# A transformer layer on eight cores: the encoding's steps in another common order, an early flag, and the last normalisations on ScalarE

### Which function is being tuned?

```python
x = _layernorm(x + attn(x, qkvw, qkvb, ow, ob))        # 32 heads of 16, 100 tokens, width 512
x = _layernorm(x + xattn(x, ctx, wq, wk, wv, wo, ln_w)) # rmsnorm(x), 32 query heads, 8 key heads, 1444 keys
x = _layernorm(x + ffn(x, gate, up, down))              # int32 weights with scales, silu(gate) * up, 1792 wide

def _rmsnorm(x, w):
    return x * rsqrt(mean(x * x) + EPS) * w
```

### Which lines change?

The program that made the list of steps is replaced by the list itself, with the same steps in another order. The flag is read from SBUF into registers during `attend`, behind its computation, and no longer at the start of `feed_forward`. The last layer norm is applied by ScalarE as scale and bias, for which GpSimd computes one more column per batch (`shift`); VectorE applied it before. In `attend`, the turn of the normed rows stands at step 8 behind a batch's last part and no longer at step 7.

```diff
@@ -162,134 +162,49 @@
-TAIL = (1, 2, 3, 3, 2)
+ENCODING = """
+inputs.0 weights.0.0 inputs.1 weights.0.1 weights.1 split.0 keys.0 keys.1 ctx_weights split.1 keys.2 split.2 queries.0
+keys.3 queries.1 weights.2 queries.2 queries.3 values.0 values.1 scores.0.0 split.3 ctx.0 ctx_values.0 split.4
+values.2 values.3 ctx.1 exp.0.0.0 turn.0.0.0 ctx_values.1 ctx.2 ctx_values.2 split.5 split.6 turn.0.0.1 exp.0.0.1
+ctx.3 ctx_values.3 split.7 split.8 turn.0.0.2 weigh.0.0.0 weigh.0.0.1 turn.0.0.3 weigh.0.0.2 ctx_read.0 ctx.4
...
+split.23 turn.1.1.3 ctx.19 ctx_read.4 ctx_values.19 weigh.1.1.2 split.24 weigh.1.1.3 rms.0 split.25 tokens.1.0 ctx.20
+ctx_values.20 normed_turned.0 tokens.1.1 ctx.21 weights.4 ctx_values.21 tokens_turned.1 split.26 ctx_turned.4
+scores.2.0 ctx.22 early_keys ctx_values.22 project.1 early_queries.0 ctx.23 ctx_values.23 exp.2.0.0 turn.2.0.0
...
+split.32 ctx_values.28 turn.2.1.0 early_queries.3 ctx.29 weigh.2.1.0 ctx_values.29 ctx.30 turn.2.1.1 split.33
+turn.2.1.2 ctx_values.30 load_queries weigh.2.1.1 split.34 rms.1 ctx_turned.6 turn.2.1.3 weigh.2.1.2 ctx.31
+ctx_values.31 weigh.2.1.3 normed_turned.1 tokens.2.0 ctx_read.7 tokens.2.1 ctx.32 ctx_values.32 split.35
...
+exp.3.1.0 max.10 ctx.39 ctx_values.39 split.43 max.11 ctx_read.9 turn.3.1.0 turn.3.1.1 max.12 split.44 max.13 ctx.40
+ctx_values.40 max.14 turn.3.1.2 weigh.3.1.0 weigh.3.1.1 exp.3.1.1 turn.3.1.3 rms.2 split.45 ctx.41 max.15 split.46
+ctx_values.41 ctx.42 max.16 weigh.3.1.2 next_keys weigh.3.1.3 ctx_values.42 ctx_turned.9 max.17 normed_turned.2
+ctx_read.10 ctx.43 max.18 max.19 tokens.3.0 ctx_values.43 tokens.3.1 max.20 tokens_turned.3 split.47 ctx.44
+ctx_values.44 max.21 max.22 max.23 max.24 ctx_turned.10 max.25 max.26 max.27 max.28 project.3 ctx.45 ctx_values.45
+ctx.46 max.29 max.30 ctx_values.46 max.31 max.32 max.33 norm.3 max.34 ctx_read.11 max.35 ctx.47 ctx_values.47 max.36
+ctx_turned.11 rms.3 normed_turned.3 max.37 max.38 query_parts.0 max.39 turn_maxima.0 query_parts.1 query_parts.2
+query_parts.3 max.40 max.41 max.42 max.43 max.44 max.45 max.46 max.47
+"""
 def encode_schedule():
-    steps = [("inputs", 0), ("weights", 0, 0), ("inputs", 1), ("weights", 0, 1), ("weights", 1)]
...
-    return steps
+    words = [word.split(".") for word in ENCODING.split()]
+    return [(word[0], *[int(n) for n in word[1:]]) for word in words]
@@ -1223,7 +1138,7 @@
             return parts
-        AFTER = {2: "o_turned", 4: "proj", 6: "norm", 7: "x2_turned"}
+        AFTER = {2: "o_turned", 4: "proj", 6: "norm", 8: "x2_turned"}
         NO_BANK = ("norm", "low", "flag")
         IN_CHAIN = {"out": 3, "o_turned": 5, "proj": 6, "norm": 6, "x2_turned": 3}
         last = [("out", PARTS - 1)] + [(kind, BATCH - 1) for kind in AFTER.values()]
@@ -1234,6 +1149,11 @@
         def loads(n, slots):
             return n // slots + (n % slots > 0)
+
+        def load_flag(engine, name):
+
+            engine.wait_ge(low_flag_done, 1)
+            flags[name] = engine.value_load(low_flag[0:1, 0:1], min_val=0, max_val=1)
         def load_piece(queue, i):
             kind, at, src = PIECES[i]
@@ -1303,6 +1223,7 @@
                     sp.dma_start(size_scratch, size_col[:, :]).then_inc(size_out, 16)
                     sp.wait_ge(size_out, 16)
                     sp.dma_start(size_row[:, :], size_scratch.rearrange("p one -> one p")).then_inc(size_in, 16)
+                    load_flag(sp, "sp")
         @block.tensor
         def _(pe):
@@ -1416,6 +1337,8 @@
                     values(s - 1)
                 for kind, at in parts[3]:
                     fill[kind](at)
+                if s == FLAG_AT + 1:
+                    load_flag(pe, "pe")
             for kind, at in last:
                 fill[kind](at)
                 occupy(nc, ps_st[:, 0, 0, 0:UW], wo_h[:, 0, 0:P], wo_h[:, 0, 0:UW], IN_CHAIN[kind])
@@ -1554,6 +1477,8 @@
             for kind, at in in_turn:
                 read[kind](at)
+                if kind == "flag":
+                    load_flag(dve, "dve")
         @block.gpsimd
         def _(pool):
@@ -1604,7 +1529,7 @@
                 if before_piece(b) == len(PIECES):
                     deviation(b)
-def feed_forward(nc, y, late_h, hid, x2, x2T_h, x2T_l, gate_h, up_h, low_flag, gate_in, gscale, up_in, uscale, down_in, dscale, y_out):
+def feed_forward(nc, y, late_h, hid, x2, x2T_h, x2T_l, gate_h, up_h, flags, gate_in, gscale, up_in, uscale, down_in, dscale, y_out):
@@ -1645,6 +1570,7 @@
         mv = sb("mv", [SEQ, BATCH, 2], F32)
         ve = sb("ve", [SEQ, BATCH], F32)
         rstd = sb("rstd", [SEQ, BATCH], F32)
+        shift = sb("shift", [SEQ, BATCH], F32)
         minus_half = sb("minus_half", [SEQ, 1], F32)
         eps = sb("eps", [SEQ, 1], F32)
@@ -1673,6 +1599,7 @@
         ve_done = sem("ve_done")
         const_done = sem("const_done")
         rstd_done = sem("rstd_done")
+        shift_done = sem("shift_done")
         out_done = sem("out_done")
         out_sent = sem("out_sent")
@@ -1694,8 +1621,6 @@
         KINDS = ("gate", "up", "down")
         sources = dict(zip(KINDS, (gate_in, up_in, down_in)))
-        def no_low(engine):
-            return engine.value_load(low_flag[0:1, 0:1], min_val=0, max_val=1) == 0
         block = ctx.enter_context(nc.Block())
@@ -1712,7 +1637,7 @@
             for n in range(STAGES):
                 load_weights(n)
             sp.dma_start(ds[:, :], dscale.partition_broadcast(SEQ)).then_inc(ds_in, 16)
-            with sp.If(no_low(sp)):
+            with sp.If(flags["sp"] == 0):
                 for n in range(STAGES, len(WEIGHTS)):
                     load_weights(n)
             with sp.Else():
@@ -1776,7 +1701,7 @@
                         outputs(tile - 1)
             occupy(nc, ps_y[:, 0, :], x2T_h[:, 0, 0:P], gate_h[:, 0, :], 12)
-            with pe.If(no_low(pe)):
+            with pe.If(flags["pe"] == 0):
                 tiles(False)
             with pe.Else():
                 tiles(True)
@@ -1795,6 +1720,9 @@
                 nc.scalar.activation(act_g[:, tile % 2, :], ps_g[:, tile % 2, 0:TOK], ACT.Silu, scale=gs[:, tile:tile + 1]).then_inc(g_act, 1)
                 for n in made_ready_after(tile):
                     make_ready(n)
+            for b in range(BATCH):
+                act.wait_ge(shift_done, b + 1)
+                nc.scalar.activation(y[:, b, :], y[:, b, :], ACT.Identity, scale=rstd[:, b:b + 1], bias=shift[:, b:b + 1]).then_inc(out_done, 1)
         @block.vector
         def _(dve):
@@ -1829,24 +1757,18 @@
                 dve.wait_ge(stats_done, b + 1)
                 nc.vector.bn_aggr(mv[:, b, :], stats[:, b, :]).then_inc(mv_done, 1)
-            def norm(b):
-                dve.wait_ge(rstd_done, b + 1)
-                nc.vector.tensor_scalar(y[:, b, :], y[:, b, :], mv[:, b, 0:1], rstd[:, b:b + 1], ALU.subtract, ALU.mult).then_inc(out_done, 1)
-
             dve.wait_ge(scale_in, 32)
-            with dve.If(no_low(dve)):
+            with dve.If(flags["dve"] == 0):
                 tiles(False)
             with dve.Else():
                 tiles(True)
             dve.wait_ge(ds_in, 16)
-            for b in range(BATCH + 2):
+            for b in range(BATCH + 1):
                 if b < BATCH:
                     dve.wait_ge(y_full, b + 1)
                     nc.vector.tensor_tensor(y[:, b, :], ps_y[0:SEQ, b, :], ds[:, :], ALU.mult).then_inc(y_scaled, 1)
                 if 0 <= b - 1 < BATCH:
                     statistics(b - 1)
-                if b >= 2:
-                    norm(b - 2)
         @block.gpsimd
         def _(pool):
@@ -1862,6 +1784,8 @@
                     nc.gpsimd.tensor_tensor(ve[:, b - 1:b], mv[:, b - 1, 1:2], eps[:, :], ALU.add).then_inc(ve_done, 1)
                     pool.wait_ge(ve_done, b)
                     nc.gpsimd.tensor_tensor(rstd[:, b - 1:b], ve[:, b - 1:b], minus_half[:, :], ALU.pow).then_inc(rstd_done, 1)
+                    pool.wait_ge(rstd_done, b)
+                    nc.gpsimd.tensor_scalar(shift[:, b - 1:b], mv[:, b - 1, 0:1], rstd[:, b - 1:b], -1.0, ALU.mult, ALU.mult).then_inc(shift_done, 1)
 def program(nc, x, xT, ctxT, wqkv, bqk, bv, wout, bout, wqT, lnw, wkvT, head_mask, wo, gate, gscale, up, uscale, down, dscale, y):
@@ -1914,8 +1838,9 @@
         gate_h = sb("gate_h", [P, EARLY, HID], F32R)
         up_h = sb("up_h", [P, EARLY, HID], F32R)
         low_flag = sb("low_flag", [1, 1], I32)
-        attend(nc, vaug, pmax, prest, kst0, kst1, qst0, qrest0, qparts, kparts, x1, wo, gate, up, down, low, x2, x2T_h, x2T_l, gate_h, up_h, low_flag, q_sent)
-        feed_forward(nc, y_sb, late_h, hid, x2, x2T_h, x2T_l, gate_h, up_h, low_flag, gate, gscale, up, uscale, down, dscale, y)
+        flags = {}
+        attend(nc, vaug, pmax, prest, kst0, kst1, qst0, qrest0, qparts, kparts, x1, wo, gate, up, down, low, x2, x2T_h, x2T_l, gate_h, up_h, low_flag, q_sent, flags)
```

(30 more changed lines are left out.)

### Where does the old version spend its time?

One profiled execution on the slowest core, in us unless ns is written; L12 is line 12 of the kernel. 1 busy time (PEld: TensorE's weight loads), 2 busy tenths in 40 slices (PEclk: granted clock), 3 DMA queues, 4 the chain that ended last, 5 costly groups with the idle time before them and its releaser, 6 DMA issues. The chain is left out here.

```text
span 592.8 us, 8879 instructions; the slowest of 8 cores (579.2 to 592.8 us)
## 1 busy us (share of the span) xinstructions
PE 532.4 (90%) x3249; PEld 366.7 (62%) x3249; DVE 332.8 (56%) x590; ACT 288.3 (49%) x467; POOL 147.3 (25%) x179
## 2 busy tenths in 40 slices
PE   6849989788898887999999999999999999999991
PEld 5747766576666656655556555655556434788880
DVE  2344245553367773588777888877787301333335
ACT  3210465514444211257876677767776885232220
POOL 1130576866657310451000101010000000000005
PEclk9989999979998998799999999999999999999996
DMA  8562264483573172984539172754621300342101
GB/s 183 146 210 72 75 188 144 139 146 109 138 183 113 63 111 64 139 152 89 97 79 148 47 120 69 118 109 81 114 56 38 61 8 2 90 138 54 55 1 58
DMA packets 35129, 59.39 MB, mean 100 GB/s; under 512 B 9945, under 2 KB 20890, under 8 KB 35050
## 3 DMA queue, kind: packets, MB, share of 16 engines
q1 hardware_dynamic: 29466, 48.55, 37.5%
q10 hardware_dynamic: 5616, 10.23, 6.9%
HBM read 49.10 MB, written 9.19 MB: 98 GB/s over the span
## 5 line engine op out<-in xcount | busy, mean ns | idle before, releaser
L1437 ACT ACTIVATE c_prob<-c_ps_st 120x800 f32<-120x800 f32 (+1 forms) x192 | 156.5, 838 | 70.6 <-PE c_ps_st L1348 66.9
L1467 DVE TENSOR_REDUCE pmax<-c_ps_mx 128x1 f32<-128x480 f32 (+1 forms) x242 | 144.8, 651 | 39.0 <-PE c_ps_mx L121 38.6
L1362 PE MATMUL c_ps_pv<-c_prob,vaug 120*17 120x400 f32 (+1 forms) x768 | 83.2, 505 | 0.4 <-ACT c_prob L1437 0.4
L1026 POOL TENSOR_TENSOR e_cx_l<-e_cx_f,e_cx_h 128x480 fp32r<-128x480 f32 (+1 forms) x48 | 60.8, 1277 | 44.5 <-ACT e_cx_h L788 43.3
L1348 PE MATMUL c_ps_st<-c_qst,kst 128*120 128x400 f32 (+1 forms) x144 | 40.8, 375 | 1.3 <-ACT c_prob L1437 1.1
L1348 PE MATMUL c_ps_st<-qst,kst 128*120 128x400 f32 (+1 forms) x144 | 40.5, 362 | 0.0
L1348 PEld LDWEIGHTS c_ps_st<-c_qst,kst 128*120 128x120 f32 (+1 forms) x144 | 22.5, 182 | 27.6 <-ACT c_prob L1437 13.4
L1578 POOL CAST gate_h<-c_stage 128x512 fp32r<-128x512 int32 x12 | 7.4, 614 | 122.1 <-DMA c_stage<-gate 122.1
L121 PE MATMUL c_ps_mx<-kst,c_qst 96*128 96x480 f32 (+3 forms) x108 | 37.5, 399 | 0.1
L1348 PEld LDWEIGHTS c_ps_st<-qst,kst 128*120 128x120 f32 (+1 forms) x144 | 24.1, 182 | 18.1 <-issue 15.5
L981 DVE TENSOR_REDUCE pmax<-e_ps_x 128x1 f32<-128x480 f32 (+1 forms) x46 | 29.1, 654 | 8.9 <-PE e_ps_x L121 8.6
(11 more groups left out here) (226 smaller groups left out, 1101.6 us busy)
## 6 DMA issues: line engine op xcount, KB each, us to landing
e_cx_f<-ctxT SPq DMA_DIRECT2D x32, 240.0 KB, 3.2
kst<-kparts_scratch SPq DMA_DIRECT2D x36, 180.5 KB, 6.6
e_cx_f<-ctxT SPq DMA_DIRECT2D x16, 242.0 KB, 3.2
f_stage<-down SPq DMA_DIRECT2D x14, 256.0 KB, 2.7
c_stage<-gate ACTq DMA_DIRECT2D x13, 256.0 KB, 3.0
c_stage<-up ACTq DMA_DIRECT2D x13, 256.0 KB, 2.7
c_stage<-down ACTq DMA_DIRECT2D x13, 256.0 KB, 3.5
e_stage<-wqkv SPq DMA_DIRECT2D x6, 512.0 KB, 9.7
```

Of the source, the lines that this page charges most:

```text
L1026: nc.gpsimd.tensor_tensor(cx_l[:, n % CX, 0:w], cx_f[:, n % CF, 0:w], cx_h[:, n % CX, 0:w].bitcast(F32), ALU.subtract).then_inc(cx_split, 1)
L1362: done = nc.tensor.matmul(ps_pv[32 * c:32 * c + VW, 0:REP * SEQ], vaug[0:KTN[k], b, k, GROUPS * part + c, :], prob[0:KTN[k], s % 2, c, :], ...
L1437: nc.scalar.activation(prob[0:KTN[k], s % 2, 2 * pair:2 * pair + 2, :], ps_st[0:KTN[k], pair, :, 0:REP * SEQ], ACT.Exp).then_inc(exp_done[ ...
L1467: nc.vector.reduce_max(out, scores, AX.X).then_inc(mx_read, 1)
```

### What were the times without the change?

| what | us |
|---|---|
| median of 3 runs | 590.69 |
| lowest, highest | 590.35, 593.26 |
| the profiled execution, slowest core's time | 594.56 |
| its span in the profile | 592.8 |
| spans of the 8 cores | 579.2 to 592.8 |

### Did it help?

The kernel now needs 2.5% less time.

| what | before | after |
|---|---|---|
| median, us | 590.81 | 577.49 |
| lowest, highest, us | 590.35, 593.26 | 576.62, 580.26 |
| ratio, with its 95% interval | | 0.9752 (0.9716 to 0.9788) |
| spans of the 8 cores, profiled execution, us | 579.2 to 592.8 | 567.9 to 575.3 |

The change made the kernel 2.5% faster. In some executions of any kernel here the cores of one die or of both show a lower granted clock and take longer; the ratios, and the means of spans over several executions further on, leave these out. First the page of the kernel after: span, busy time of the engines, and the busy tenths of TensorE and its granted clock in 40 slices of 14.4 us.

The account below looks back on a forecast made before the run. The prediction took TensorE, busiest in the encoding yet idle behind waits in the common order, as what holds the kernel up. Sum: -3.6 - 3 - 2 + 2 + 1.2 = -5.4 us, about 585.3 us, range 580 to 590.5.

Parts of the forecast that it names:

- TensorE's waits for steps that stand behind others in the common order: Encoding, first 236 us: TensorE, the busiest engine, idles behind steps another engine holds up; the new order attacks these waits.
- the value weights' split behind queries 1: Encoding: queries 2 and 3 run while the weights arrive, so the values begin near 44.5 us, not 48.10: minus 3.6 us.
- the token turns' waits: Encoding: waits for the split of the normed rows (5.7 us, three times) lose their cause for the second batch alone: minus 3 us.
- the probability turns' waits: Encoding: TensorE's waits for ScalarE (4.9 us) are halved: minus 2 us.
- new waits: Encoding: waits that the new order itself brings, an estimate: plus about 2 us.
- the compressed chain of the last batch: Before the attention: reductions, norm and queries add 5 us waits; with late weights and longer end, 594 us; slower given 0.12.
- the end becomes 1.2 us longer: End of kernel, GpSimd leading: one more small GpSimd operation per batch, most in that chain, plus 1.2 us; ScalarE's normalisation gains nothing.
- the flag and the later turn in the attention: Early flag reading and later turn: counted as zero, since filler products ahead of the branch cover the reading.

### Why the prediction had the sign and not the size

It forecast 585.3 us, between 580 and 590.5; the kernel takes 577.49 us where it took 590.81, a gain of 13.3 us against the 5.4 forecast.

The main cause of the outcome is the new order of the encoding's steps. With the list alone, and the end, the flag and the later turn as before, the kernel takes 576.88 us, a ratio of 0.9746 (0.9707 to 0.9784) beside 0.9752 for the full change. The attention's first exponential starts 13.7 us sooner in the mean of the cores (226.9 us for 240.6). Up to there both kernels make the same 1319 products; TensorE is idle for 25.3 us where it was idle for 37.2, and busy for 201.7 where it was busy for 203.5. Most of this lies between ScalarE's first and tenth reading of a context unit's keys, the middle stretch: it is 9.5 us shorter (110.4 us for 119.9), and TensorE is idle in it for 7.7 us where it was idle for 17.9. The last stretch of the encoding, from the tenth unit to the attention, kept its length (58.5 us for 58.6).

What the prediction said, step by step. A turn is a transpose on TensorE; waits are TensorE's, those of 0.15 us and more, from the start to the attention, as means of the cores:

- That TensorE's waits for steps that stand behind others in the common order hold up the encoding: right.
- That the value weights' split behind queries 1 is worth 3.6 us: right within the noise. With that one step moved in the kernel before, the ratio is 0.9939, which is 3.6 us (1.5 to 5.7); that it is the same to the tenth is luck, and the mean of the cores' spans fell by 2.4. The wait of 6.44 us is the slowest core's; in the mean it was 2.5. The step that waited was queries 3, and not queries 2 as the prediction has it; the mechanism is the one it gave.
- That the token turns' waits give 3 us, for the second batch alone: too small. All waits ahead of these turns fall from 7.2 to 2.0 us, those of other batches with them (the third's from 1.91 to 0.84 us). With the last weights' split moved, which had caused the longest of them (3.44 us), the middle stretch is 3.3 us shorter, and 1.9 us of that is busy time: the time at 1.2 GHz in the stretch falls from 6.9 us to 1.8. The prediction priced the wait and not the slower matmuls that ran at half the clock behind it.
- That the probability turns' waits are halved, to give 2 us: too small, and the half rested on no row. They fall from 6.0 to 2.3 us. Moving the context turns and the early queries uniformly in the kernel before gave nothing (6.8 us of these waits, ratio 0.9973, 0.9938 to 1.0009); the list, which sets each place by itself, took most of them away.
- Waits left out of the sum: those at the start of a context unit, for ScalarE's copies, fell from 3.0 to 1.6 us, those ahead of the running maxima from 4.7 to 3.7, and the last queries' wait of 1.4 us for the split of the normed rows went.
- That new waits give back 2 us: about right. Turns of rows and turns of values wait 3.4 us where they waited 1.4.
- That the compressed chain of the last batch could put 5 us of new waits before the attention, the strongest way to the other side: it did not. Between the tenth unit and the attention TensorE is idle for 8.6 us where it was idle for 8.1.
- That the end becomes 1.2 us longer: right in kind, 0.9 us (13.2 us from the last matmul to the end where it was 12.3), with four more GpSimd operations of 0.26 us and a normalisation of 0.81 us on ScalarE where VectorE's last one took 0.55.
- That the flag and the later turn in the attention are worth nothing: nothing shows otherwise. From the attention's start to the last matmul the full change takes 332.3 us, the kernel before 332.1 and the one with the list alone 332.6.

So the step that failed is the size of the sum's gains behind the first. The two terms for the turns were set at 3 and 2 us and their waits fell by 5.2 and 3.7; the other shorter waits (3.8 us) and the faster work of TensorE (1.8 us busy time less, with 7.7 us at 1.2 GHz where it was 23.5) were put at nothing. The three gains less the new waits made 6.6 us in the forecast, and the attention starts 13.7 us sooner.

What stays open is which placements carry the gain. With the value weights' split behind queries 1 and the last weights' split later, the two longest waits, the attention starts 3.8 of the 13.7 us sooner. About 6 us of the middle stretch's gain belong to placements that no run took alone. That they are shorter waits of TensorE is read from the two traces; which placements they hang on was not separated. With the two moves and the uniform shift of context turns and early queries together, the timed ratio is 0.9818 (0.9760 to 0.9875), but the attention started at 236.8 us, as with the two moves; that does not settle whether the waits add up.

### What carries over to other kernels?

Where several engines walk one common order, a short operation that the busiest engine waits for can stand behind a long one of another engine; look for each such pair in the timeline, since moving one step by one place gave 3.6 us here. When an order is replaced as a whole, add up all the idle time of the busiest engine in the stretch, down to gaps of 0.3 us, as a measure of what it can give: here that was 17.9 us from the first to the tenth context unit, of which 10.2 went. It is no strict bound, as work that ran at the lower clock can get faster too (1.9 us with one step moved). A uniform shift of two kinds of step only moved such waits here (6.0 to 6.8 us), as the pairs stand differently at each place.

### What was not expected of the hardware?

In the middle of the encoding, between the first and the tenth context unit, every core of the kernel before spent time at a granted clock of 0.5 (1.2 GHz), 6.9 us in the mean, and none of the cores of the kernel after did. Each time the clock fell there, TensorE had just waited, or was waiting, for one of three single waits: of 3.44 us (on all eight cores), of 1.91 us (on five) and of 1.98 us (on all eight, on one just behind the stretch). In the kernel after the longest wait in the stretch is 1.5 us. With the worst wait shortened from 3.44 us to 0.68, in the kernel with the last weights' split moved, the time at 1.2 GHz fell to 1.8 us, though a new wait of 1.94 us stood close behind; behind that one the clock fell on four cores of eight. And without such stretches the eight cores agree in the length of that part within 0.1 us (110.3 to 110.4), where they lay between 119.1 and 120.2 us before; what still differs between them in the encoding is above all the beginning (54.4 to 62.6 us), which waits for the weights.
